# Image work one step further ahead, scatters spaced out, and ScalarE's copies in front of its exponentials

## What was changed

The image is loaded and filtered for b+3 in step b, in late slots (differences in slot 12, absolute values in 13, the sum and clip in 18), and one more step runs in front (-3). The text gather stays in slot 0, for b+2. In SyncE's queue the store of h_res moves in front of the load of k's middle parts, and the load of the weights into step -2. On GpSimd the scatters go from slots 4, 5, 8, 9, 10, 10 to 4, 5, 8, 8, 10, 11, and the last-part subtraction waits for both high-part casts. On ScalarE the copy of the transposed probabilities stands in front of the exponentials of its slot, and the copy of the normalised rows for the gate moves from slot 17 to 18. On TensorE the transposes of those rows move from slot 16 to 17, and the gate's matmuls all to slot 18.

```diff
--- before.py
+++ after.py
@@ -290,7 +290,7 @@
 
         def run_steps(step):
 
-            for b in range(-2, B + 2):
+            for b in range(-3, B + 2):
                 step(b, b % 2)
 
         def run_tiles(eng, step):
@@ -309,7 +309,7 @@
 
         def has(b):
 
-            return 0 <= b < B, 1 <= b <= B, 2 <= b <= B + 1, 0 <= b + 1 < B, 0 <= b + 2 < B
+            return 0 <= b < B, 1 <= b <= B, 2 <= b <= B + 1, 0 <= b + 1 < B, 0 <= b + 2 < B, 0 <= b + 3 < B
 
 
         @block.sync
@@ -332,20 +332,21 @@
             sp.wait_ge(x_zeroed, 3)
 
             def step(b, par):
-                att, tail, tail2, proj, inp = has(b)
-                b0, b1, b2 = b - 1, b + 1, b + 2
-                if inp:
-                    if b2 >= 1:
-                        sp.wait_ge(diffs_ready, b2 * 2)
-                        sp.wait_ge(text_in, b2 * 16)
-                    img, txt = x[b2], x_txt[b2]
+                att, tail, tail2, proj, inp, pre = has(b)
+                b0, b1, b3 = b - 1, b + 1, b + 3
+                if b == -2:
+                    load_weights()
+                if pre:
+                    if b3 >= 1:
+                        sp.wait_ge(diffs_ready, b3 * 2)
+                    img, txt = x[b3], x_txt[b3]
                     sp.dma_start(x_here[:, :, 0:IMG], img.rearrange("(j p) c -> p j c", p=P)).then_inc(x_in, 16)
                     sp.dma_start(x_below[:, 0, 0:IMG], img[1:P + 1, :]).then_inc(x_in, 16)
                     sp.dma_start(x_below[0:112, 1, 0:IMG], img[P + 1:P + 113, :]).then_inc(x_in, 16)
                     sp.dma_start(x_below[112:127, 1, 0:IMG], img[P + 113:IMG, :]).then_inc(x_in, 16)
+                    if b3 >= 1:
+                        sp.wait_ge(text_in, b3 * 16)
                     sp.dma_start(text_idx[0:TXT, :], txt.rearrange("(t a) -> t a", a=1)).then_inc(idx_in, 16)
-                    if b2 == 0:
-                        load_weights()
                 if b == -1:
                     sp.dma_start(nbias[:, :, :], pos_bias.rearrange("h q k -> q h k")).then_inc(bias_in, 16)
 
@@ -386,9 +387,9 @@
                     write_part(1, 1, part2_ready)
                     load_stack(0, 2, q_stack[par1], Q_SLOTS)
                     write_part(1, 2, part3_ready)
-                    load_stack(1, 1, k_stack[par1], K_SLOTS)
                     if tail:
                         store_h2()
+                    load_stack(1, 1, k_stack[par1], K_SLOTS)
                     load_stack(1, 2, k_stack[par1], K_SLOTS)
                     vt = v_win[par1]
 
@@ -490,8 +491,8 @@
                     ins.then_inc(root_step if i < NEWTON - 1 else rstd_ready, 1)
 
             def step(b, par):
-                att, tail, tail2, proj, inp = has(b)
-                b9, b0, b1, b2 = b - 2, b - 1, b + 1, b + 2
+                att, tail, tail2, proj, inp, pre = has(b)
+                b9, b0, b1, b2, b3 = b - 2, b - 1, b + 1, b + 2, b + 3
 
                 def scatter(kk, j):
                     n = TILES[j][1]
@@ -509,6 +510,7 @@
 
                 def split_last(n):
                     pool.wait_ge(part2_ready, b1 * 2 + n + 1)
+                    pool.wait_ge(part1_ready, b1 * 2 + 2)
                     if b1 >= 1:
                         pool.wait_ge(parts_out[n][2], b1 * PART_OUT)
                     pool.tensor_tensor(parts[:, 2 * n:2 * n + 2, 2, :], rest[:, :, :], parts[:, 2 * n:2 * n + 2, 1, :],
@@ -533,24 +535,6 @@
                             pool.wait_ge(xn_ready, b2 * 3 - 3)
                         pool.indirect_dma_start(h_in[par][0:TXT, 2, :], None, table,
                                                 bass.IndirectOffsetOnAxis(text_idx[0:TXT, 0:1], 0)).then_inc(text_in, 16)
-                    if inp and k == 0:
-                        pool.wait_ge(x_in, b2 * 64 + 64)
-                        if b2 >= 1:
-                            pool.wait_ge(image_ready, b2)
-                        pool.tensor_tensor(diag[:, :, :], x_here[:, :, 0:IMG], x_below[:, :, 1:IMG + 1],
-                                           ALU.subtract).then_inc(diffs_ready, 1)
-                    if inp and k == 0:
-                        pool.tensor_tensor(anti[:, :, :], x_below[:, :, 0:IMG], x_here[:, :, 1:IMG + 1],
-                                           ALU.subtract).then_inc(diffs_ready, 1)
-                    if inp and k == 2:
-                        pool.wait_ge(conv_step, b2 * 3 + 2)
-                        pool.tensor_tensor(diag[:, :, :], diag[:, :, :], anti[:, :, :], ALU.add).then_inc(conv_step, 1)
-                        pool.wait_ge(conv_step, b2 * 3 + 3)
-                        if b2 >= 2:
-                            pool.wait_ge(res_ready, b2 - 1)
-                            pool.wait_ge(xn_ready, b2 * 3 - 3)
-                        pool.tensor_scalar(h_in[par][:, 0:2, :], diag[:, :, :], 1.0, 0.0, ALU.min, ALU.max)\
-                            .then_inc(image_ready, 1)
                     if att and k == 3:
                         if b >= 2:
                             pool.wait_ge(wo_done, b * 2 - 2)
@@ -569,13 +553,21 @@
                         split_rest(1)
                     if tail2 and k == 8:
                         scatter(0, 2)
+                        scatter(1, 0)
                     if proj and k == 9:
                         split_last(1)
-                    if tail2 and k == 9:
-                        scatter(1, 0)
                     if tail2 and k == 10:
                         scatter(1, 1)
+                    if tail2 and k == 11:
                         scatter(1, 2)
+                    if pre and k == (12 if b > -2 else 15):
+                        pool.wait_ge(x_in, b3 * 64 + 64)
+                        if b3 >= 1:
+                            pool.wait_ge(image_ready, b3)
+                        pool.tensor_tensor(diag[:, :, :], x_here[:, :, 0:IMG], x_below[:, :, 1:IMG + 1],
+                                           ALU.subtract).then_inc(diffs_ready, 1)
+                        pool.tensor_tensor(anti[:, :, :], x_below[:, :, 0:IMG], x_here[:, :, 1:IMG + 1],
+                                           ALU.subtract).then_inc(diffs_ready, 1)
                     if (tail or inp) and k == 13:
                         if tail:
                             if b0 >= 1:
@@ -606,6 +598,15 @@
                         pool.tensor_tensor(h_res[1 - par][:, :, :], h_in[1 - par][:, :, :],
                                            bo_row[:, :].unsqueeze(1).to_broadcast([P, NT, D]), ALU.add)\
                             .then_inc(res_ready, 1)
+                    if pre and k == 18:
+                        pool.wait_ge(conv_step, b3 * 3 + 2)
+                        pool.tensor_tensor(diag[:, :, :], diag[:, :, :], anti[:, :, :], ALU.add).then_inc(conv_step, 1)
+                        pool.wait_ge(conv_step, b3 * 3 + 3)
+                        if b3 >= 2:
+                            pool.wait_ge(res_ready, b3 - 1)
+                            pool.wait_ge(xn_ready, b3 * 3 - 3)
+                        pool.tensor_scalar(h_in[1 - par][:, 0:2, :], diag[:, :, :], 1.0, 0.0, ALU.min, ALU.max)\
+                            .then_inc(image_ready, 1)
 
             run_steps(step)
             pool.wait_ge(h2_stored, 32 * B)
@@ -645,11 +646,17 @@
                         act.activation(qk[:, 2 * n + c, :], m_bank[:, c, 0:S], ACT.Identity,
                                        bias=(bq_col if n == 0 else bk_col)[:, c:c + 1],
                                        scale=(-SCALE if n == 0 else 1.0)).then_inc(qk_ready, 1)
-                    if tail and k == 17:
+                    if tail and k == 18:
                         act.wait_ge(x2T_done, b0 + 1)
                         if proj:
                             act.wait_ge(part3_ready, b1 * 2 + 2)
                         act.activation(x2T[:, :, :], m_bank[:, :, 0:S], ACT.Copy).then_inc(x2T_ready, 1)
+                    if (k - 3) % NG != DVE_G and ((k >= 3 and att) or (k < 3 and tail)):
+                        n, r = b * G + (k - 3), (k - 3) % 2
+                        act.wait_ge(pT_done, n + 1)
+                        if n >= 2:
+                            act.wait_ge(pv_done, n - 1)
+                        act.activation(probsT[:, r, :], t_bank[:, r, :], ACT.Copy).then_inc(pT_by_act, 1)
                     if (k >= 1 and att) or (k < 1 and tail):
 
                         r = (k - 1) % 4
@@ -663,12 +670,6 @@
                         e = k // 2 - 1
                         act.dma_start(w1_sb[:, e], w1[e].rearrange("(c p) n -> p c n", p=P)).then_inc(expert_weights_in, 16)
                         act.dma_start(w3_sb[:, e], w3[e].rearrange("(c p) n -> p c n", p=P)).then_inc(expert_weights_in, 16)
-                    if (k - 3) % NG != DVE_G and ((k >= 3 and att) or (k < 3 and tail)):
-                        n, r = b * G + (k - 3), (k - 3) % 2
-                        act.wait_ge(pT_done, n + 1)
-                        if n >= 2:
```

(22 more changed lines are left out.)

## What the kernel has to compute

```python
# h: [16, 333, 256]
h = clip(abs(x - x_right_below) + abs(x_below - x_right), 0, 1)   # the image, zero padded
h = concatenate([h, table[x_txt]], axis=1)
h = h + attn(layernorm(h), Wq, bq, Wk, bk, Wv, bv, Wo, bo, pos_bias)
h = h + experts(layernorm(h), gate_w, w1, w2, w3)
# attn: for each of 5 windows (starts 0, 64, 128, 192, 205) and 16 heads
scores = einsum('bhnqd,bhnkd->bhnqk', qw, kw) * scale + pos_bias
ow = einsum('bhnqk,bhnkd->bhnqd', softmax(scores), vw)
# ow is added up at the rows of its window, divided by the count of windows, then @ Wo + bo
# experts: softmax(x @ gate_w.T), the best 2 of 8, each row through silu(x @ w1) * (x @ w3) @ w2, weighted
```

## The kernel as it stood

| | us |
|---|---|
| time, median of 3 | 1339.53 |
| time of the profiled execution | 1337.21 |
| its span | 1335.4 |
| TensorE busy | 1153.5 (86%) |
| VectorE busy | 856.0 (64%) |
| ScalarE busy | 712.9 (53%) |
| GpSimd busy | 588.7 (44%) |

### One profiled run, no edit

One profiled execution on the slowest core, in us unless ns is written; L12 is line 12 of the kernel. 1 busy time (PEld: TensorE's weight loads), 2 busy tenths in 40 slices (PEclk: granted clock), 3 DMA queues, 4 the chain that ended last, 5 costly groups with the idle time before them and its releaser, 6 DMA issues.

```text
span 1335.4 us, 34370 instructions
## 1 busy us (share of the span) xinstructions
PE 1153.5 (86%) x10510; PEld 948.7 (71%) x10511; DVE 856.0 (64%) x4259; ACT 712.9 (53%) x1976; POOL 588.7 (44%) x750
## 2 busy tenths in 40 slices
PE   1385999989988988898899845999999999999996
PEld 1254666666666666666666534999999999999995
DVE  4283888988898889888888744444444444444442
ACT  0195888988898889888888921111111111111110
POOL 6442456655665566556545332322222222222232
PEclk9697999999999999999999977999999999999998
DMA  4693664366436643564355153332332333323322
GB/s 115 141 246 85 129 137 97 98 134 137 97 93 139 137 103 96 131 150 92 96 115 132 33 165 97 51 47 47 48 49 49 48 47 47 47 48 47 47 47 32
DMA packets 98395, 123.33 MB, mean 92 GB/s; under 512 B 15544, under 2 KB 87416, under 8 KB 95192
## 3 DMA queue, kind: packets, MB, share of 16 engines
q1 hardware_dynamic: 75880, 89.96, 29.5%
q0 software_dynamic: 18576, 24.47, 11.6%
q10 hardware_dynamic: 3808, 7.34, 1.9%
HBM read 69.35 MB, written 46.07 MB: 86 GB/s over the span
## 4 chain that ended last, share of the span: by engine, by line
PE 50%; DMA 15%; DVE 9%; issue 8%; SPq 6%; POOL 5%; ACT 3%; another core or an unknown queue 0%; POOLq 0%; DVEq 0%; ACTq 0%
PE s_bank L1219 12%; PE t_bank L1219 12%; PE o_bank L1234 12%; DMA qk_parts<-parts_flat 10%; PE m_bank L1037 4%; DMA out_dram<-h_res 4%; SPq L372 3%; DVE probs L782 2%; SPq L365 2%; PE o_bank L1085 2%; PE t_bank L1069 2%; PE m_bank L1208 2%; POOL h_res L606 1%; ACT probs L659 1%; PE s_bank L1058 1%
## 5 line engine op out<-in xcount | busy, mean ns | idle before, releaser
L659 ACT ACTIVATE probs<-probs,neg_max 128x128 f32<-128x128 f32 x1280 | 407.3, 395 | 19.5 <-DVE neg_max L782 19.4
L782 DVE CUSTOM_DVE_ANT_0 probs<-s_bank,nbias 128x128 f32<-128x128 f32 x1280 | 294.4, 292 | 102.0 <-PE s_bank L1058 71.1
L704 ACT ACTIVATE v_all<-s_bank 128x512 f32<-128x512 f32 x91 | 54.4, 598 | 285.7 <-PE s_bank L1219 266.1
L1069 PE MATMUL t_bank<-ident,probs 128*128 128x128 f32 x1280 | 194.8, 275 | 0.0
L1085 PE MATMUL o_bank<-probsT,v_all 128*32 128x128 f32 x2560 | 136.7, 286 | 47.3 <-ACT probsT L671 28.6
L1234 PE MATMUL o_bank<-stacks,v_all 128*128 x728 | 172.4, 380 | 0.4 <-issue 0.4
L617 POOL DMA_INDIRECT out_dram<-wq_sb,nbias x46 | 74.6, 1622 | 194.0 <-DVE wq_sb L986 172.7
L1058 PE MATMUL s_bank<-stacks 96*128 96x128 bf16 x1280 | 126.7, 221 | 36.9 <-DMA stacks<-qk_parts 35.2
L1058 PEld LDWEIGHTS s_bank<-stacks 96*128 96x128 bf16 x1280 | 94.2, 100 | 81.0 <-DMA stacks<-qk_parts 37.8
L617 POOL DMA_INDIRECT out_dram<-wk_sb,nbias x45 | 73.0, 1622 | 176.0 <-DVE wk_sb L986 173.1
L671 ACT ACTIVATE probsT<-t_bank 128x512 f32<-128x512 f32 x240 | 139.8, 583 | 17.2 <-PE t_bank L1069 15.9
(11 more groups left out here) (159 smaller groups left out, 2029.1 us busy)
## 6 DMA issues: line engine op xcount, KB each, us to landing
stacks<-qk_parts SPq DMA_DIRECT2D x192, 166.5 KB
qk_parts<-parts_flat SPq DMA_DIRECT2D x192, 83.2 KB
nbias<-expert_slots SPq DMA_DIRECT2D x91, 129.0 KB
w_sb<-in_L_ffn_w_dram ACTq DMA_DIRECT2D x14, 512.0 KB
v_all<-v_all SPq DMA_DIRECT2D x64, 96.0 KB, 3.4
x_here<-in_x_dram SPq DMA_DIRECT2D x16, 256.0 KB
out_dram<-h_res SPq DMA_DIRECT2D x16, 256.0 KB
stacks<-in_L_ffn_w_dram SPq DMA_DIRECT2D x8, 512.0 KB
```

What stands on the lines that cost most here:

```text
L659: ins = act.activation(seg, seg, ACT.Exp, bias=neg_max[:, r, i:i + 1], scale=-1.0)
L704: act.activation(hidT[r % 2], s_bank[:, r % 2, :], ACT.Silu).then_inc(silu_ready, 1)
L782: ins = dve.tensor_tensor_reduce(probs[:, r, i * WIN:(i + 1) * WIN], s_bank[:, k % 2, i * WIN:(i + 1) * WIN], nbias[:, h, :], 1.0, BIG, AL ...
L1069: mm = pe.transpose(t_bank[:, (k - 3) % 2, i * WIN:(i + 1) * WIN], probs[:, r, i * WIN:(i + 1) * WIN], ident[:, :])
```

## A guess before measuring

No single engine sets the pace of the attention steps; a chain of waits between in-order queues does. Gains of 1.4, 0.6 and 0.2 us less 0.8 lost: net 1.4 us in each of 16 steps, 22 us, so 1317 us (1296 to 1338).

## Timing with the edit

Faster: a run takes 2.9% less time than it did.

The kernel after takes 1298.53 us (median; 1297.55 to 1299.13) beside 1338.57 us for the kernel before (1331.55 to 1339.61): a ratio of 0.9711, with a 95% interval of 0.9676 to 0.9746. That is 40 us, or 2.5 us in each of 16 steps. All of it is gained in the steps: the last store of h_res is issued at 745.9 us of the span and was at 785.9 us, and the expert loop behind it is as long as before.

What follows compares the result with a forecast made beforehand.

Steps and rivals of the forecast that it cites:

- Faster, between 1296 and 1338 us: Whole kernel: expected 1317 us, between 1296 and 1338, all from the attention steps; faster given 0.75.
- The wait for the store and the differences, 1.4 us a step: GpSimd's residual copy waits for the h_res store, then VectorE for image differences; moving both earlier gains about 1.4 us a step.
- The slowed cast, 0.6 us a step: VectorE's high-part cast of k, 1.34 us while GpSimd worked, takes perhaps half alone; gain about 0.6 us a step.
- The copies in front of the exponentials, 0.2 us a step: ScalarE's copies of transposed probabilities come earlier for TensorE's weight loads, but ScalarE can idle for transposes; gain 0.2 us a step.
- The idling of ScalarE: With the copies ahead of the exponentials ScalarE can idle for the transposes; 0.5 us a step in the slower case.
- The spaced scatters and the later last part, 0.8 us a step lost: GpSimd's later subtraction and second scatter in its slot delay k's last part about 1.5 us, partly hidden; 0.8 us lost.

## Looking back

### Why the prediction was right in direction and half short in size

**The main cause.** The kernel before had VectorE stand still twice in each step, and the change removed both. From 150 to 710 us it waited 19.5 us for the image differences, and in 12 slots it stood for 31.6 us in all (26.1 of them with no releaser named) behind three scatters in a row, with its scores already there; the kernel after has neither. With the image work alone put back, the kernel took 1319.15 us instead of 1298.53 (20.6 us more); with the last scatters alone put back in a row, 1318.7 us (20.2 us more), and the stand-still was back in 13 slots, 2.7 us each time. In the kernel before each alone brought little: spacing the scatters 3.6 us, image and store 7 us. All parts together bring 40. Each engine's queue is in order, so what one stand-still no longer takes goes in part into other waits: with the scatters spaced alone, VectorE's wait for the differences rose to 22.9 us and GpSimd's for the store from 52.3 to 61.3. With one of the two missing the whole rest of the change still brought 19.6 and 19.8 us, so the smaller parts count too; a kernel with these two parts and no other was not run.

**Faster, between 1296 and 1338 us: right, near the low end (1298.53).** The steps were held by waits between queues and not by an engine. TensorE's busy time did not change (1153.5 and 1152.3 us), but its share from 400 to 500 us rose from 90.70 to 95.92 us.

**The wait for the store and the differences, 1.4 us a step: right in size, wrong in being free-standing.** The image put back costs 20.6 us, 1.3 us a step, and the store put back 5.8 us. But they don't bring that by themselves: moved without the rest, both together gave 7 us, 0.4 us a step, with VectorE's stand-still behind the scatters still there (33.7 us in 13 slots). The chain was also not only the store, the residual copy and the differences: between them GpSimd's gather of the text rows waited 28.9 us for its indices from 150 to 710 us, and 47.3 with the image put back. The kernel after has no such wait.

**The slowed cast, 0.6 us a step: right.** The cast of k's high part ran from 441.19 to 442.61 us (1.42 us, of which the chain of waits counts 1.34) beside GpSimd's subtraction, which ran from 440.83 to 442.24 us; all 32 casts of high parts take 0.50 to 0.51 us in the kernel after, where GpSimd waits. Without the added wait the kernel took 1306.47 us, 7.9 us more, or 0.5 us a step; that includes what GpSimd's other work then does to the rest. The Trainium skill's page "SBUF — State Buffer" (SBUF: two separate sides) calls the port pair of VectorE and GpSimd "an exclusive lock, not a bandwidth split": a VectorE operation in a two-port mode and a GpSimd operation can't run side by side. The trace agrees in that the cast, begun during the subtraction, ended only 0.37 us after it; by a lock for the whole instruction that rest would be the 0.50 us of a cast alone, so the measured one is a little shorter.

**The copies in front of the exponentials, 0.2 us a step: too small.** The idling of ScalarE that it was cut down for came, 31.1 us of waits for the transposes from 150 to 710 us in the kernel after. Yet behind the exponentials again the copies cost 7.8 us, 0.5 us a step. Part of that may be VectorE, which in that run stood 1.1 to 1.5 us behind a pair of scatters in 13 steps. Alone they brought nothing (1337.84 us): TensorE's wait for ScalarE's copies fell from 20.7 to 9.9 us, that for VectorE's copy grew from 16.0 to 23.9, and the copy in front was now itself held behind the scatters, by 1.85 us in one step looked at.

**The spaced scatters and the later last part, 0.8 us a step lost: the step that failed.** It was counted as a cost, since a second scatter in slot 8 pushes the subtraction back. In the whole change no loss showed: from 150 to 710 us TensorE waited 0.5 us for the stacks before and 0.4 us after. With the scatters spaced alone it did: 6.0 us, 0.4 us a step, half of what was counted, and the kernel was 3.6 us faster all the same. In its place stood a gain that the prediction did not have, VectorE no longer standing behind the scatters: 20.2 us when the row is put back. The sign was in the trace of before: from 400 to 500 us two waits of VectorE, 5.3 us together, whose releaser the profile gave as "remote", which I passed over for the wait that I had an explanation for:

```profile
DVE probs L782 <- remote: 5.3, 2, 2.7
```

That term, 0.8 us lost where putting the scatters back costs 1.3 us a step, and the copies are most of the shortfall: 22 us forecast, 40 measured. The sum also took its terms as independent. One by one, the six parts undone cost 20.6, 20.2, 7.9, 7.8, 5.8 and 1.2 us, 63.5 together, for a gain of 40.

**What stays open.** Why VectorE does not start. Its maxima of slot 12 began 1.89 us after the start of the third scatter in a step of the kernel before, 1.92 us in one of the run with the copies alone moved, and 1.69 us in one of the run with the scatters put back in a row. ScalarE stood too: its copy of transposed probabilities began 2.04 us after its transposes had ended in the run with the copies alone moved. TensorE ran on. The same page of the Trainium skill, in the same section, holds that only the shared pair makes engines contend and that ScalarE waits for no one. The maxima read scores from PSUM and one operand from SBUF, and ScalarE was late too, so that lock does not explain what is measured. The runs show that three scatters in a row bring it and spacing them removes it, not how; and since a pair of scatters was enough for 1.1 to 1.5 us in the run with the copies behind the exponentials, the number in the row is not the whole rule.

### What to carry to other kernels

When no engine is full and the queues are in order, list every wait of the engines per step, those with an unknown releaser too, and ask of each which loop it stands in: parts that brought 3.6 and 7 us alone were each worth some 20 us in the finished kernel, so try a part both ways, added alone and undone from the whole. A wait of 46.5 us on an engine with slack cost 5.8 us, and 18.0 us of waits on the busiest engine showed a cost of 1.2 us, within the spread, so the length of a wait is no price. In this kernel it paid to put other work between GpSimd's indirect DMAs, and to keep its large operations away from VectorE's casts.

### What the runs showed of the hardware that I had not expected

- Three indirect scatters of GpSimd in a row (about 1.0 us each, 0.30 us apart) are followed by a stand-still of VectorE of about 2.5 to 3.0 us, with ScalarE held too in some steps. It was there in the profiles of the kernel before (31.6 us in 12 slots), of the copies alone moved (12 slots, 8 of them over 2 us), of image and store alone moved (33.7 us in 13) and of the scatters put back (34.9 us in 13). With the scatters spaced by other operations, no wait over 2.0 us stood in front of the maxima from 150 to 710 us.
- A pair of scatters can do it too: with the copies behind the exponentials, VectorE's maxima started 1.1 to 1.5 us after their scores in 13 steps, 1.5 to 1.8 us after the start of the second scatter.
- VectorE's absolute values of the first differences (128 x 512) take 1.30 us beside GpSimd's subtraction of the second and 0.42 us without it: the median of 16 fell from 1296 ns in the kernel before to 418 in the kernel after.
